# Edge attention of a graph network: three stages per layer put into one loop, with the logit's product and sum in one VectorE instruction

**Trace summary.** The page is one execution under the profiler, slowest core; times in us unless marked ns, Lnnn a source line. Parts: engine busy times, 40 slices in busy tenths (PEclk is TensorE's granted clock), DMA queues, the critical chain, the costliest instruction groups (busy, mean ns, idle before and its releaser), DMA issues. The chain is left out here.

```text
span 5525.1 us, 100584 instructions
## 1 busy us (share of the span) xinstructions
PE 4305.9 (78%) x18184; PEld 3334.6 (60%) x18185; DVE 3873.6 (70%) x9462; ACT 1622.6 (29%) x3397; POOL 2790.3 (51%) x3446
## 2 busy tenths in 40 slices
PE   3977999999996588868999999999478853149970
PEld 2556778787875366634777877777356642126650
DVE  4445888888887788855888888888688887212222
ACT  0121211111111588811111111111078851013320
POOL 1013666666664577701666666666177754430015
PEclk9988999999998799989999999999699985569995
DMA  3468999999998466634999999999566653522225
GB/s 90 137 217 278 367 359 356 360 361 366 359 356 279 163 235 230 234 126 154 363 355 348 354 358 352 359 356 353 165 219 234 232 170 100 184 91 64 64 79 153
DMA packets 868599, 1378.56 MB, mean 250 GB/s; under 512 B 92069, under 2 KB 702437, under 8 KB 840134
## 3 DMA queue, kind: packets, MB, share of 16 engines
q1 hardware_dynamic: 401926, 556.03, 31.5%
q0 software_dynamic: 154544, 502.26, 25.9%
q10 hardware_dynamic: 312080, 319.73, 16.7%
HBM read 1027.26 MB, written 350.41 MB: 249 GB/s over the span
## 5 line engine op out<-in xcount | busy, mean ns | idle before, releaser
L829 PE MATMUL logits_ps<-logits_We,logits_ea 112*128 112x256 f32 x7040 | 1881.2, 390 | 195.9 <-DVE logits_prod L853 170.0
L782 POOL DMA_INDIRECT logits_kv<-kvD,logits_ix x1760 | 1670.2, 949 | 654.0 <-issue 470.1
L829 PEld LDWEIGHTS logits_ps<-logits_We,logits_ea 112*128 112x128 f32 x7040 | 1357.3, 195 | 448.2 <-DVE logits_prod L853 217.0
L848 DVE TENSOR_TENSOR logits_kvj<-logits_kv,logits_ps 128x512 f32<-128x512 f32 x1760 | 1183.0, 677 | 375.4 <-DMA vjD<-logits_kvj 336.7
L832 PE MATMUL logits_ps<-acc,logits_oht 128*128 x3520 | 1076.8, 387 | 0.0
L1058 PE MATMUL agg_ps<-agg_w,agg_oh 128*128 128x260 f32 x3520 | 845.6, 394 | 177.6 <-DVE acc L1073 145.2
L795 ACT ACTIVATE logits_far<-logits_kb,logits_npart 128x1024 f32<-128x1024 uint8 x220 | 252.7, 1149 | 2154.5 <-issue 1006.5
L1007 POOL TENSOR_TENSOR agg_w<-agg_vb,L 128x256 f32<-128x256 f32 x1100 | 754.9, 716 | 240.5 <-PE agg_ps L1058 138.9
L1058 PEld LDWEIGHTS agg_ps<-agg_w,agg_oh 128*128 128x128 f32 x3520 | 612.2, 189 | 410.9 <-DVE acc L1073 267.3
L832 PEld LDWEIGHTS logits_ps<-acc,logits_oht 128*128 128x128 f32 x3520 | 688.9, 196 | 100.8 <-issue 0.6
L853 DVE TENSOR_TENSOR logits_prod<-logits_kvj,logits_ps 128x256 f32<-128x256 f32 x1760 | 723.8, 411 | 0.0
(11 more groups left out here) (228 smaller groups left out, 2873.4 us busy)
## 6 DMA issues: line engine op xcount, KB each, us to landing
vjD<-logits_kvj ACTq DMA_DIRECT2D x220, 1024.0 KB
agg_vb<-vjD SPq DMA_DIRECT2D x220, 1024.0 KB
logits_ea<-ea_t_dram SPq DMA_DIRECT2D x1760, 112.0 KB
logits_kv<-kvD,logits_ix POOLq DMA_INDIRECT x1760, 6.3
logits_kb<-relD SPq DMA_DIRECT2D x220, 128.0 KB
kvD<-nodes_kvs ACTq DMA_DIRECT2D x98, 256.0 KB
xsD<-mix_zr POOLq DMA_DIRECT2D x27, 512.0 KB
exp_xr<-xsD SPq DMA_DIRECT2D x108, 128.0 KB
```

Source lines behind the costliest of these rows:

```text
L782: nc.gpsimd.indirect_dma_start(out=kv[:, j, :], out_offset=None, in_=g.kvD, in_offset=bass.IndirectOffsetOnAxis(ap=ix[:, h, j % HT:j % HT ...
L829: nc.tensor.matmul(ps[:, j % HT, 0:D], ea[:, j, c, :], We[:, c, :], start=(c == 0), stop=(c == 1))
L848: nc.vector.tensor_tensor(kvj[:, j // HT, j % HT, :, :], kv[:, j, :].rearrange("p (w d) -> p w d", w=2), ps[:, j % HT, 0:D].unsqueeze(1).t ...
```

**Old kernel.**

| what | us |
|---|---|
| median of 3 runs | 5510.19 (5508.95 to 5521.19) |
| the profiled execution, its own time | 5526.86 |
| its span in the profile | 5525.1 |
| TensorE busy | 4305.9 (78%) |
| VectorE busy | 3873.6 (70%) |
| ScalarE busy | 1622.6 (29%) |
| GpSimd busy | 2790.3 (51%) |

**Reference program.**

```python
e = (edge_attr @ We).reshape(-1, H, C)          # H = 4, C = 64
kj = k[src] + e
vj = v[src] + e
logits = jnp.einsum('ehc,ehc->eh', q[dst], kj) / np.sqrt(C)
m = segment_max(logits, dst, num_segments=n)
ex = jnp.exp(logits - m[dst])
denom = segment_sum(ex, dst, num_segments=n)
agg = segment_sum(vj * (ex / (denom[dst] + 1e-16))[:, :, None], dst, num_segments=n)
```

**Patch.**

`logits`, `seg_max` and `aggregate` become one stage, `edges`, a loop over 44 chunks of 20 steps. The value rows stay on the chip in a ring of 40 steps instead of going through memory. VectorE takes two steps at a time: one instruction adds `e` to two steps of `k`, one to two steps of `v`, and then `tensor_tensor_reduce` forms product and sum, one instruction per step and head. A running maximum per destination is kept by short scans once per chunk. The weighing moves to ScalarE, five instructions per step; the sums are accumulated 36 steps behind, one instruction per step. `plan` also writes tables for the scans to memory. `acc` gets one block more and its denominators move beside each head.

```diff
-def logits(nc, z, g, layer, a):
-    T, HT = 16, 8
...
-                        nc.vector.tensor_tensor(kvj[:, j // HT, j % HT, :, :], kv[:, j, :]..., ALU.add).then_inc(s_add, 1)
...
-                        nc.vector.tensor_tensor(prod[:, u % 4, :], kvj[:, u // HT, u % HT, 0, :], ps[:, u % HT, D:2 * D],
-                                                ALU.mult).then_inc(s_prod, 1)
...
-                        nc.vector.tensor_reduce(g.L[:, bass.ds(s - 2, 1), :]..., AX, ALU.add)
...
+T, HT, LAG, RV = 20, 10, 36, 40
+A = D + H
+CA = C + 1
...
+def edges(nc, z, g, layer, a):
...
+        ps = st.ps("ps", [P, 4, 2 * D])
+        pa = st.ps("pa", [P, 2, 2 * D])
...
         @block.scalar
...
+                    if lagged(c, j):
+                        need(act, s_ape, n - 3)
...
+                        for h in range(H):
+                            nc.scalar.activation(w[:, j % 4, h * CA:h * CA + C], vj[:, slot, h * C:(h + 1) * C], ACT.Copy,
+                                                 scale=ex[:, x, h, k:k + 1])
+                        nc.scalar.activation(w[:, j % 4, :].rearrange("p (h k) -> p h k", h=H)[:, :, C], ex[:, x, :, k], ACT.Copy).then_inc(s_w, 1)
...
         @block.tensor
...
+                        need(pe, s_prod, c * HT + j // 2 - 1)
+                        for k in range(2):
+                            nc.tensor.matmul(ps[:, j % 4, 0:D], ea[:, j % HT, k, :], We[:, k, :], start=(k == 0), stop=(k == 1))
...
+                        nc.tensor.matmul(ps[:, j % 4, D:2 * D], oht[:, j // HT, (j % HT) * P:(j % HT + 1) * P], g.q[...], ...).then_inc(s_pe, 1)
...
+                        pe.wait_ge(s_w, n + 1)
+                        need(pe, s_acc, n - 1)
+                        nc.tensor.matmul(pa[:, j % 2, 0:A], oh[:, par, (j + 4) % HT, :], w[:, j % 4, :], start=True, stop=True).then_inc(s_ape, 1)
...
         @block.vector
...
+            def add(c, j, b):
+                nc.vector.scalar_tensor_tensor(out=at, in0=at, scalar=g.flag[:, bass.ds(n, 1)], in1=pa[:, j % 2, 0:A],
+                                               op0=ALU.mult, op1=ALU.add).then_inc(s_acc, 1)
...
+                for q in range(HT):
+                    j = 2 * q
...
+                        add(c, j, here[(j + 4) % HT])
...
+                        nc.vector.tensor_tensor(kj[:, q % 2, :, :], kv[:, both, 0:D], e, ALU.add).then_inc(s_kj, 1)
...
+                        nc.vector.tensor_tensor(vj[:, p * T + j:p * T + j + 2, :], kv[:, both, D:2 * D], e, ALU.add).then_inc(s_vj, 1)
...
+                        add(c, j + 1, here[(j + 5) % HT])
...
+                        for r in range(2):
+                            for h in range(H):
+                                cols = slice(h * C, (h + 1) * C)
+                                ins = nc.vector.tensor_tensor_reduce(prod[:, q % 2, r, cols], kj[:, q % 2, r, cols],
+                                                                     ps[:, (j + r) % 4, D + h * C:D + (h + 1) * C],
+                                                                     1.0, 0.0, ALU.mult, ALU.add, Lc[:, p, h, j + r:j + r + 1])
+                        ins.then_inc(s_prod, 1)
...
+                            nc.vector.tensor_tensor_scan(FB[:, 0:P], pen[:, o, 0, :], MT, -FAR, ALU.add, ALU.max).then_inc(s_m, 1)
...
-                logits(nc, z, g, layer, a)
-                seg_max(nc, z, g, layer)
-                aggregate(nc, z, g, layer)
+                edges(nc, z, g, layer, a)
```

More of the change, by code:

```diff
@@ L191, in _ @@
             sp.wait_ge(s_key, 48)
+            sp.wait_ge(s_r0, 16)
+            sp.dma_start(r0[:, :], g.r0D.partition_broadcast(P)).then_inc(s_bb, 16)
+            sp.wait_ge(s_w, 1)
+            for o, t in enumerate((kp, kn)):
+                sp.dma_start(g.penD.rearrange("(p u) k e -> p u k e", p=P)[:, :, o, :], t[:, :].rearrange("p (u e) -> p u e", e=P)).then_inc(s_pst, 16)
+                sp.dma_start(g.whD[o, :].rearrange("(p u) -> p u", p=P), wh[:, o, :]).then_inc(s_pst, 16)
+            sp.wait_ge(s_pst, 64)
         @block.gpsimd
@@ L266, in _, with heads @@
                 nc.tensor.transpose(pt[:, i % 2, 0, :], rows[:, j, :], g.ident[:, :]).then_inc(s_tr, 1)
-            pe.wait_ge(s_w, 1)
-            for o in range(2):
-                nc.tensor.transpose(pw[:, o, :], wp4[:, o, :], g.ident[:, :]).then_inc(s_wt, 1)
+def heads(ap, form):
+    return ap.rearrange(form, h=H)
 def need(eng, sem, value):
@@ L462, in _ @@
             nc.vector.memset(eps[:, :], EPS).then_inc(s_eps, 1)
+            if one:
+                nc.vector.memset(g.acc[:, :, D:A], 0.0)
+                nc.vector.memset(g.acc[:, 0, 0:D], 0.0)
             dve.wait_ge(s_w, 16 * NW)
@@ L485, in denominators @@
             def denominators(i):
-                nc.vector.tensor_scalar(den[:, :, :], g.acc[:, bass.ds(i * UB, UB), D:D + H], 1e-16, None, ALU.add).then_inc(s_stat, 1)
+                nc.vector.tensor_scalar(den[:, :, :], heads(g.acc[:, bass.ds(i * UB, UB), :], "p b (h k) -> p b h k")[:, :, :, C], 1e-16, None, ALU.add).then_inc(s_stat, 1)
                 dve.wait_ge(s_stat, i + 1)
@@ L724, in _ @@
             turns(dve, NB // UB, out)
-def logits(nc, z, g, layer, a):
-    T, HT = 16, 8
-    NS = z.NS
-    with Stage(nc, f"logits{layer}") as st:
+def edges(nc, z, g, layer, a):
+    NS, NCH = z.NS, z.NS // T
+    with Stage(nc, f"edge{layer}") as st:
         We = st.sb("We", [EP, 2, D])
-        ea = st.sb("ea", [EP, T, 2, P])
+        ea = st.sb("ea", [EP, HT, 2, P])
         kb = st.sb("kb", [P, 2, HT * P], U8)
-        far = st.sb("far", [P, HT * P])
         npart = st.sb("npart", [P, 1])
@@ L751, in logits @@
-        block = st.block()
+        kv = st.sb("kv", [P, HT, 2 * D])
+        kj = st.sb("kj", [P, 2, 2, D])
+        vj = st.sb("vj", [P, RV, D])
+        prod = st.sb("prod", [P, 2, 2, D])
+        Lc = st.sb("Lc", [P, 2, H, 32])
+        pen = st.sb("pen", [P, 2, 2, P])
+        wp = st.sb("wp", [P, 2, 2, T])
+        FB = st.sb("FB", [P, 2 * P])
+        TT = st.sb("TT", [P, 32])
+        X = st.sb("X", [P, 32])
+        Y = st.sb("Y", [P, 40])
+        R = st.sb("R", [P, 1])
+        GX = st.sb("GX", [P, 32])
@@ new lines, in edges @@
+        GY = st.sb("GY", [P, 32])
+        F2 = st.sb("F2", [P, P])
+        B2 = st.sb("B2", [P, P])
+        Df = st.sb("Df", [P, P])
+        dl = st.sb("dl", [P, 1])
+        fe = st.sb("fe", [P, 1])
+        mask4 = st.sb("mask4", [P, H])
+        rowm = st.sb("rowm", [P, H])
+        Ym = st.sb("Ym", [P, H])
+        fn = st.sb("fn", [P, H])
+        ex = st.sb("ex", [P, 2, H, 32])
+        oh = st.sb("oh", [P, 2, HT, P])
+        w = st.sb("w", [P, 4, A])
+        ps = st.ps("ps", [P, 4, 2 * D])
@@ new lines, in edges, with chunks @@
+        s_oh, s_w, s_ape, s_acc, s_init = (st.sem(n) for n in ("s_oh", "s_w", "s_ape", "s_acc", "s_init"))
+        s_resc, s_vinit, s_off, s_abs = (st.sem(n) for n in ("s_resc", "s_vinit", "s_off", "s_abs"))
+        s_mt, s_m, s_D, s_et, s_ex, s_dl, s_fe, s_Y, s_fm = (
+            st.sem(n) for n in ("s_mt", "s_m", "s_D", "s_et", "s_ex", "s_dl", "s_fe", "s_Y", "s_fm"))
+        NM = 12
+        block = st.block()
+        def chunks(eng, chunk, after=2):
+            for c in range(4):
+                chunk(c, c % 2, c // 2, None)
+            with eng.Fori(2, NCH // 2) as i:
+                kept = chunk(2 * i, 0, i, None)
+                chunk(2 * i + 1, 1, i, kept)
+            for c in range(NCH, NCH + after):
+                chunk(c, c % 2, c // 2, None)
@@ L753, in _, with main, lagged, closed @@
+        def main(c):
+            return not isinstance(c, int) or c < NCH
+        def lagged(c, j):
+            return not isinstance(c, int) or 0 <= c * T + j - LAG < NS
+        def closed(c):
+            return not isinstance(c, int) or 0 < c <= NCH
         @block.sync
@@ L768, in _ @@
-            turns(sp, NS // T, body)
+                    if j == 4:
+                        keys(2 * c + 1, 1)
+                    if j == 14 and (not isinstance(c, int) or c + 1 < NCH):
+                        keys(2 * c + 2, 0)
+                    if j == 10:
+                        need(sp, s_m, NM * (c - 1) - 1)
+                        sp.sem_inc(s_spare, 1)
+                        for h in range(H):
+                            sp.dma_start(pen[32 * h:32 * h + 32, p, :, :], g.penD[bass.ds(c * T, 32), :, :]).then_inc(s_pen[p], 16)
+                        sp.dma_start(wp[:, p, :, :], g.whD[:, bass.ds(c * T, T)].partition_broadcast(P)).then_inc(s_pen[p], 16)
@@ L770, in _, with offsets @@
+                    need(sp, s_pe, s - HT + 1)
+                    sp.dma_start(ea[:, j % HT, :, :].rearrange("p c e -> p (c e)"),
+                                 a["ea_t"][bass.ds(tiles[j % HT], 1), :, :].rearrange("o p n -> (o p) n")).then_inc(s_ea[j % HT], 16)
+            chunks(sp, chunk, after=0)
         @block.gpsimd
         def _(pool):
[L772 to L781, removed]
+            def offsets(m, par):
```

(170 more changed lines are left out.)

347 lines of the change are left out of this document (73 added, 274 removed).

**Predicted.** VectorE was to bound the edge stages: additions 0.60, accumulation 0.34, product-and-sums 0.96, chunk work 0.22 and waits 0.08 make 2.20 us per step, 1.94 ms per layer, 90 us worse for both; 5590 us, range 5230 to 5950 (8 in 10).

**Outcome.** New time over old: 1.1082, so slower.

| | before | after |
|---|---|---|
| median | 5512.0 us (8 runs) | 6111.55 us (8 runs) |
| ratio after / before | | 1.1082, 95% interval 1.107 to 1.1094 |
| profiled execution, its own time | 5526.86 | 6101.86 |
| its span | 5525.1 | 6100.0 |

The kernel is 600 us slower. The time lies in the edge stages: in layer 1 VectorE's first instruction of the new stage starts at 474.9 us and the next stage's first at 2668.1, 2193 us, where the three stages, measured alike, took 1901 (468.1 to 2368.9); in layer 2 the new stage takes 2199 us and the three took 1925. What lies behind the second edge stage is unchanged.

A forecast was written before the change was run, and what follows sets the result against it.

The forecast's parts named there:

- with 0.08 for waits: New edge loop: VectorE's waiting, put at 0.08 us per step on top of its instructions, for 2.20 us per step.
- 0.24 us for a product-and-sum: New edge loop, VectorE: price taken for one 64-element product-and-sum, 0.96 us per step for four heads.
- The lower price that the prediction named: VectorE's 64-element product-and-sum would cost 0.13 us if it overlapped its neighbours, about 0.21 if it ran through alone.
- The accumulation, 0.34 us in the sum: New edge loop, VectorE: accumulating 260 elements was to cost 0.34 us per step.
- The work once per chunk: VectorE, each chunk: four scans of 0.41 us and some ten instructions of about 0.16, about 4.3 us or 0.22 per step.
- TensorE at 1.56 us per step would not bind: New edge loop: TensorE's four matmuls of 0.39 us would not bind unless VectorE came near 1.8 us per step.
- VectorE sets the pace ... and will set it again: Edge stages: VectorE sets the pace before and after the change; before, the three stages took 2.15 us per step.
- The strongest other way: Small instructions pipeline at about 0.16 us, VectorE 1.88 us per step, kernel near 5240 us; faster by over 0.2% had 0.42.

**Why the prediction was wrong.**

It forecast 5590 us, slower by about 80, and the kernel took 6111.55: the direction was right, the size was not, and the sum came as near as it did because two errors ran against each other. The direction was luck as well: the forecast laid the loss on VectorE's work, 2.12 us per step without waits, and that work measured 1.86, less than the 2.15 us per step that the three stages had taken.

**The main cause of the 600 us is waiting between the engines inside the new loop.** ScalarE stood 11.4 us in each chunk of 20 steps for a small Exp whose input VectorE makes late, and behind it had no lead with the weights that TensorE and VectorE wait for. With this one Exp put three steps later, and its reader on VectorE one pair later, the same arithmetic took 5717.8 us, 394 us less. VectorE's loads of block numbers from a table are the second part; one of them stood as 2.5 to 2.9 us of idle time in every chunk. Without the loads (the sums then go to other blocks than they should) the kernel took 5904.7 us in one run, 207 less, and without both waits 5516.3, also one run, as fast as the three separate stages.

**The step that failed: "with 0.08 for waits".** The prediction let the new loop run at the sum of VectorE's instructions plus 0.08 us of waiting per step. VectorE waited 0.61 us per step (247 of 1000 us, in 20.2 chunks of 20 steps): 97 us for TensorE's sums, 96 at the loads and the return of the loop, 39 for TensorE's `e` and `q`. 0.53 us more in 1760 steps is 933 us. The kernel before showed only waits of separate stages, where rings of 8 and 16 buffers gave each engine room; the new loop puts a chain of VectorE, ScalarE and TensorE through one chunk with 4 buffers of weights, 2 of sums and 4 of TensorE's `e` and `q`, and each engine meets each link at a fixed place of its order. The code showed those places: ScalarE's wait for `dl`, the Exp's input, stands ahead of step 9's weights, and VectorE makes `dl` at the end of its pair of steps 6 and 7.

**The term that was too large: 0.24 us for a product-and-sum.** From start to start it was 0.14 us, with the read of the accumulator hidden; four cost 0.57 us per step and not 0.96. The lower price that the prediction named, 0.13 for instructions that overlap, was the right one. 0.39 us in 1760 steps is 690 us the other way. With product and sum as two large instructions per pair of steps the kernel took 6216.7 us, 105 slower, so the accumulating instruction did not cost the time.

**Two smaller terms.** The accumulation, 0.34 us in the sum, measured 0.40, 106 us in 1760 steps. The work once per chunk was 0.22 us per step in the sum, though its own terms (four scans of 0.41 us and ten instructions of 0.16) make about 0.16; it measured 0.29 (1.86 in all, less 0.60 for the additions, 0.40 and 0.57). One instruction more than makes up the difference to 0.22, the rescaling of a block: 2.33 us, against 0.44 when GpSimd's subtraction at the same time was cut to one column. That run's total fell by only 72 us.

**TensorE at 1.56 us per step would not bind:** it did not, but the number was near by luck. It counted four matmuls of 0.39 us; a step of the new loop shows eight rows, four for `e`, two for `q` and two for the sum, that start 0.22 us apart, 1.74 us in all (here 1.85 us lie between the starts of two steps, of which 0.11 is a transpose):

```profile
1443.08 1.03 PE L936 MATMUL edge_ps<-edge_We,edge_ea 112*128 112x256 f32 x4
1443.95 0.60 PE L939 MATMUL edge_ps<-acc,edge_oht 128*128 x2
...
1444.49 0.60 PE L959 MATMUL edge_pa<-edge_w,edge_oh 128*128 128x260 f32 x2
1444.93 1.03 PE L936 MATMUL edge_ps<-edge_We,edge_ea 112*128 112x256 f32 x4
```

So TensorE had little room under VectorE's 1.86, and it passed ScalarE's delay on to VectorE. With the Exp moved and the loads left out the two were busy alike, 891 and 892 of 1000 us.

**"VectorE sets the pace ... and will set it again"** was wrong as far as pace meant its work: it was busy 75% of the time in the stage. Nor was the stage before free of gaps: from 600 to 1500 us VectorE stood 112 us there for the store of the value rows. **The strongest other way**, small instructions that overlap, 1.88 us per step and about 5240 us, had VectorE's work nearly right (1.80 and 0.08 for waits; 1.86 measured) and left the same waits out. Its 1.88 makes 1.65 ms per layer and a kernel of about 5050 us; 5240 goes by the upper end of its range, 1.75 ms.

Open: why the table's load costs 2.5 to 2.9 us at one place of the chunk and 0.15 to 0.7 at the other; a wait for VectorE's own scans directly ahead of the first, which leaves nothing queued to cover it, would explain it, and was not tried. Nor was the return of the loop in every second chunk: 3.7 to 4.2 us in the changed kernel, where a load of six block numbers stands as well, and 2.6 to 3.3 without the loads.

**What to carry to other kernels.**

When stages that each run at one engine's pace are fused into one loop, the sum of the busiest engine's instructions is a lower bound only: walk each engine's order through one turn and mark, for every wait, what the waiter could have done first and how many steps of lead its buffers give it. A small instruction that waits for the tail of another engine's chain belongs as late in its own engine's order as its reader allows: here, moving one 0.2 us Exp was worth 394 us. Price small back-to-back instructions by start-to-start distance, not by their durations in the rows.

**What the runs showed of the hardware that was not expected.**

- A 64-element product-and-sum with accumulator on VectorE shows as a row of 214 ns and one of 81 ns, yet they start 0.14 us apart, no more than the line through larger instructions gives (1.04 ns per element and 0.066 us).
- A VectorE instruction with both inputs in SBUF stood for a GpSimd instruction that reads SBUF: the rescaling took 2.06 to 2.60 us and ended 0.3 us after GpSimd's subtraction, and took 0.44 us without it; a 20-element scan grew from 253 to 721 ns in the run where it came to lie under that subtraction. The Trainium skill says so ("SBUF — State Buffer", section "Who interferes with whom": two SBUF inputs contend with a GpSimd instruction that reads SBUF), and the trace agrees. Instructions with one input in SBUF and one in PSUM kept their length under the same subtraction: in the run without the table loads the sum into `acc` took 0.48 us there and the addition of `e` 0.68.
- Loading ten block numbers into VectorE's registers showed as 2.5 to 2.9 us of "issue" in one place (2.52 in one chunk, 2.88 in the next), unchanged with GpSimd's subtraction cut, and gone without the load.
